# A rotary attention's preparation: rotary products and projection thirds issued between a tile's transposes

**Trace summary.** The page is one execution under the profiler, slowest core; times in us unless marked ns, Lnnn a source line. Parts: engine busy times, 40 slices in busy tenths (PEclk is TensorE's granted clock), DMA queues, the critical chain, the costliest instruction groups (busy, mean ns, idle before and its releaser), DMA issues.

```text
span 2182.4 us, 32588 instructions
## 1 busy us (share of the span) xinstructions
PE 1797.6 (82%) x12810; PEld 784.7 (36%) x12810; DVE 1335.2 (61%) x2790; ACT 1341.1 (61%) x1330; POOL 33.7 (2%) x82
## 2 busy tenths in 40 slices
PE   5867588888888785783977689999999999998388
PEld 4545411111111364552655323333333333332356
DVE  5585700000000465667878888888888888882687
ACT  1013599999999542221756536666666666667266
POOL 2000000000000000110000000000000000000000
PEclk9979799999999896895999879999999999999589
DMA  1000000000000000000000000000000000000100
GB/s 51 1 15 0 0 1 1 1 1 1 1 1 1 6 0 0 1 30 10 1 6 1 1 1 1 1 1 1 1 1 1 1 1 1 1 1 1 39 1 20
DMA packets 10524, 11.10 MB, mean 5 GB/s; under 512 B 1984, under 2 KB 8480, under 8 KB 10400
## 3 DMA queue, kind: packets, MB, share of 16 engines
q1 hardware_dynamic: 10400, 9.36, 1.5%
HBM read 8.25 MB, written 1.05 MB: 4 GB/s over the span
## 4 chain that ended last, share of the span: by engine, by line
PE 54%; ACT 19%; DVE 15%; issue 10%; DMA 0%; DVEq 0%; ACTq 0%; SPq 0%
ACT BIG L1234 14%; PE banks L1113 11%; PE banks L1067 11%; PE banks L1094 10%; PE banks L992 3%; PE banks L976 2%; DVE BIG L1822 2%; PE banks L636 2%; PE banks L826 2%; DVE W4K L2011 2%; PE banks L587 1%; ACT BIG L1323 1%; PE banks L911 1%; PE banks L915 1%; PE banks L801 1%
## 5 line engine op out<-in xcount | busy, mean ns | idle before, releaser
L1349 ACT ACTIVATE probs<-banks 128x1024 f32<-128x1024 f32 x512 | 496.3, 1021 | 265.5 <-PE banks L1094 265.1
L1995 DVE TENSOR_REDUCE W4K<-banks 128x1 f32<-128x512 f32 x944 | 590.3, 684 | 80.7 <-PE banks L1067 76.9
L1234 ACT ACTIVATE BIG<-banks 128x1536 f32<-128x1536 f32 x342 | 459.2, 1591 | 1.4 <-PE banks L664 1.2
L1067 PE MATMUL banks<-BIG 128*128 128x512 f16 x1024 | 352.1, 393 | 14.3 <-DVE W4K L2011 11.7
L1094 PE MATMUL banks<-BIG 128*128 128x512 f16 x1024 | 305.0, 381 | 3.7 <-DVE W4K L2020 2.5
L676 PE MATMUL banks<-BIG 128*32 128x512 f32 x2048 | 274.5, 608 | 6.0 <-DVE W4K L1663 5.6
L1113 PE MATMUL banks<-probs,W4K 128*32 128x512 f32 x2048 | 272.8, 605 | 0.4 <-ACT probs L1349 0.4
L1067 PEld LDWEIGHTS banks<-BIG 128*128 128x128 f16 x1024 | 80.9, 99 | 297.2 <-DVE W4K L1995 210.8
L664 PE MATMUL banks<-BIG 32*128 32x512 f16 x1024 | 134.2, 386 | 61.8 <-ACT BIG L1234 61.8
L1663 DVE COPY W4K<-banks 128x512 f32<-128x512 f32 x16 | 11.1, 692 | 268.0 <-PE banks L676 268.0
L1094 PEld LDWEIGHTS banks<-BIG 128*128 128x128 f16 x1024 | 97.5, 98 | 130.0 <-ACT probs L1349 22.2
(11 more groups left out here) (334 smaller groups left out, 1951.0 us busy)
## 6 DMA issues: line engine op xcount, KB each, us to landing
BIG<-in_m_w SPq DMA_DIRECT2D x2, 1024.0 KB, 5.5
BIG<-W4K SPq DMA_DIRECT2D x64, 1.0 KB
out<-X SPq DMA_DIRECT2D x1, 1024.0 KB, 5.1
a_proj<-in_a_proj SPq DMA_DIRECT2D x16, 1.0 KB
BIG<-in_f_B SPq DMA_DIRECT2D x1, 256.0 KB, 2.9
BIG<-in_f_A SPq DMA_DIRECT2D x1, 256.0 KB, 3.1
a_proj<-in_r_wr SPq DMA_DIRECT2D x1, 256.0 KB, 2.8
W4K<-in_r_br SPq DMA_DIRECT2D x1, 256.0 KB, 3.0
```

Of the source, the lines that this page charges most:

```text
L1067: return pe.matmul(bank, RQ[:, head, tile * P:(tile + 1) * P], RK[:, head, c * CT:(c + 1) * CT], start=True, stop=True)
L1234: act.activation(cprobs[:, m % CRING:m % CRING + w, :], banks[:, m % (2 * CW):m % (2 * CW) + w, :], ACT.Exp, scale=1.0 / (S_COS * S_COS * ...
L1349: act.activation(probs[:, kt % 2, 2 * half:2 * half + 2, :], banks[:, 2 * half:2 * half + 2, :], ACT.Exp, scale=1.0 / (S_ROT * S_ROT * (DH ...
L1995: dve.tensor_reduce(mxp[:, n // MCH % 2, n % MCH:n % MCH + 1], bank, AX, ALU.max).then_inc(ring_taken, 1)
```

**Starting point.**

| what | value |
|---|---|
| median of 3 runs | 2182.89 us (2182.58 to 2184.97) |
| the profiled execution's own time | 2184.48 us |
| its span in the trace | 2182.4 us |
| busy over the span: TensorE matmul, VectorE, ScalarE | 1797.6, 1335.2, 1341.1 us |
| mean granted TensorE clock over the span | 0.922 of full |
| busy from 1175 to 1200 us, inside the preparation: TensorE, VectorE, ScalarE | 19.41, 21.04, 20.22 of 25 us, granted clock 1.00 |

**Task.**

```python
q = (x @ Wq + bq).reshape(B, S, H, Dh)
k = (x @ Wk + bk).reshape(B, S, H, Dh)
v = (x @ Wv + bv).reshape(B, S, H, Dh)
r = (x @ Wr + br).reshape(B, S, H, Dr)
q = jnp.concatenate([q, r], axis=-1)
k = jnp.concatenate([k, r], axis=-1)
scores = jnp.einsum('bqhd,bkhd->bhqk', q * scale, k)
attn = jax.nn.softmax(scores, axis=-1)
out = jnp.einsum('bhqk,bkhd->bqhd', attn, v).reshape(B, S, H * Dh)
```

**Change tried.** On TensorE, the rotary product of the next tile is issued after the second of the four groups of a tile's transposes; before, it was issued ahead of the first group. The 12 projections of the next chunk, issued together between tiles 1 and 2 before, are cut into three thirds of 4, each issued after the third group of tiles 0, 1 and 2. The transposes of the normalised tokens of the chunk after the next are issued after the third group of tile 3. VectorE normalises the first two chunks ahead of the loop, and then the chunk after the next between tiles 2 and 3; it takes q, k and v of the next chunk after tile 3 where it took them between tiles 2 and 3. ScalarE's copies of the normalised transposes move with them. The instructions and their sizes are the same.

```diff
--- before.py
+++ after.py
@@ -1012,15 +1012,19 @@
                 pe.wait_ge(r_taken, c * TPC + (t + 1))
                 pe.matmul(ps[5 + t % 2], rot_xnT[c % 2][:, t * P:(t + 1) * P], r_wr[:, :], start=True, stop=True).then_inc(r_psum, 1)
 
-            def rot_qkv(c):
-                transposed(6, c)
-                if c > 0:
-                    pe.wait_ge(v_ready, 2 * NC + c)
-                for t in range(TPC):
-                    for j in range(3):
-                        mm = pe.matmul(ps[2 + j][:, t * P:(t + 1) * P], rot_xnT[c % 2][:, t * P:(t + 1) * P],
-                                       r_wqkv[:, j * D:(j + 1) * D], start=True, stop=True)
-                mm.then_inc(qkv_psum, 1)
+            def rot_qkv(c, third):
+                if c == NC:
+                    return
+                if third == 0:
+                    transposed(6, c)
+                    if c > 0:
+                        pe.wait_ge(v_ready, 2 * NC + c)
+                for n in range(TPC * third, TPC * third + TPC):
+                    t, j = divmod(n, 3)
+                    mm = pe.matmul(ps[2 + j][:, t * P:(t + 1) * P], rot_xnT[c % 2][:, t * P:(t + 1) * P],
+                                   r_wqkv[:, j * D:(j + 1) * D], start=True, stop=True)
+                if third == 2:
+                    mm.then_inc(qkv_psum, 1)
 
             def rot_transposes(c, t):
                 pe.wait_ge(rstack_ready, c * TPC + (t + 1))
@@ -1031,25 +1035,22 @@
                         mm = pe.transpose(ps[(1, 7)[v % 2]].bitcast(F16)[:, h * P:(h + 1) * P], stack[:, t % 2, 8 * (v % 2) + h, :],
                                           ident16[:, :])
                     mm.then_inc(rT_psum, 1)
+                    if v == 1 and c * TPC + t + 1 < NT:
+                        rotary((c * TPC + t + 1) // TPC, (t + 1) % TPC)
+                    if v == 2:
+                        if t < TPC - 1:
+                            rot_qkv(c + 1, t)
+                        elif c + 2 < NC:
+                            front(6, c + 2)
 
             front(6, 0)
-            rot_qkv(0)
+            for third in range(3):
+                rot_qkv(0, third)
             rotary(0, 0)
+            front(6, 1)
             for c in range(NC):
-                more = c + 1 < NC
-                rotary(c, 1)
-                rot_transposes(c, 0)
-                if more:
-                    front(6, c + 1)
-                rotary(c, 2)
-                rot_transposes(c, 1)
-                if more:
-                    rot_qkv(c + 1)
-                rotary(c, 3)
-                rot_transposes(c, 2)
-                if more:
-                    rotary(c + 1, 0)
-                rot_transposes(c, 3)
+                for t in range(TPC):
+                    rot_transposes(c, t)
             pe.sem_inc(xT_psum, 1)
             pe.wait_ge(rT_act, 4 * NT + 2)
 
@@ -1322,13 +1323,13 @@
                     act.wait_ge(rT_psum, c * (4 * TPC) + (4 * t + v + 1 + 8))
                     act.activation((RQ, RK)[v // 2][:, 8 * (v % 2):8 * (v % 2) + 8, c * CT + t * P:c * CT + (t + 1) * P],
                                    ps[(1, 7)[v % 2]].bitcast(F16).rearrange("p (h t) -> p h t", h=8), ACT.Copy).then_inc(rT_act, 1)
+                    if t == TPC - 1 and v == 2 and c + 2 < NC:
+                        rot_front(c + 2)
 
             rot_front(0)
+            rot_front(1)
             for c in range(NC):
-                rot_copies(c, 0)
-                if c + 1 < NC:
-                    rot_front(c + 1)
-                for t in range(1, TPC):
+                for t in range(TPC):
                     rot_copies(c, t)
             act.sem_inc(xT_ready, 1)
 
@@ -1958,17 +1959,16 @@
                 dve.tensor_copy(rk[:, :, R:2 * R], rq[:, :, 2 * R:3 * R]).then_inc(rstack_ready, 1)
 
             front(6, 0)
+            front(6, 1)
             rot_take(0)
             for c in range(NC):
-                more = c + 1 < NC
-                rot_stack(c, 0)
-                if more:
-                    front(6, c + 1)
-                rot_stack(c, 1)
-                rot_stack(c, 2)
-                if more:
+                for t in range(TPC - 1):
+                    rot_stack(c, t)
+                if c + 2 < NC:
+                    front(6, c + 2)
+                rot_stack(c, TPC - 1)
+                if c + 1 < NC:
                     rot_take(c + 1)
-                rot_stack(c, 3)
             dve.sem_inc(xn_ready, 1)
 
             turn = 0
```

**Predicted.** VectorE was taken to set the preparation's pace, then a closed ring of 5.69 us a tile: fifteen intervals of 85.4 us against 72.8, 12.6 us more, plus about 0.5 for the first tile, giving 2196 us, between 2191 and 2207.

**Outcome.** Slower: a run takes 0.98% more time than it did.

| | before | after |
|---|---|---|
| median of 5 runs each | 2184.22 us | 2205.45 us |
| ratio of after to before, 95% interval | | 1.0098 [1.0084, 1.0112] |
| span in the trace | 2182.4 us | 2203.3 us |
| first transposes of tile 0 to first transposes of tile 15 | 1154.59 to 1227.42 us, 72.83 us | 1154.72 to 1247.71 us, 92.99 us |
| mean granted TensorE clock in that stretch | 0.98 | 0.87 |

The changed kernel is 21 us slower. The 15 intervals between the first transposes of the 16 tiles took 20.16 us more, so nearly all of it lies there.

What follows compares the result with a forecast made beforehand.

Steps and rivals of the forecast that it cites:

- a closed ring between VectorE and TensorE: Preparation: stack, 16 transposes, rotary product and next stack wait on each other in turn; 5.69 us a tile.
- The ring's length: Preparation, per tile: stack 3.60, handover 0.06, transposes 1.07, product 0.91, handover back about 0.05; 5.69 us.
- the sum: Preparation: fifteen tile intervals make 85.4 us where there were 72.8, so 12.6 us more.
- The wait for the projections: VectorE in the preparation: its 2.21 us standstill once a chunk, for 12 projections in one block, would go.
- taking q, k and v and normalising: VectorE in the preparation: both fall into its new 2.1 us standstill and cost nothing; the taking is 1.99 us.
- the case in which the products came early enough: Preparation: about 2.9 us of VectorE's waits a chunk go, some 10 us, giving 2173 us; chance of faster 0.04.
- VectorE setting the pace of the preparation: Preparation before the change: VectorE sets the pace, with a stack of 3.60 us a tile.
- half a microsecond in the first tile: First tile's transposes: after an idle stretch they took 1.72 instead of 1.07 us, so about 0.5 us is added.
- the lower clock: TensorE, idle nearly 2 us a tile, may drop its clock: up to 1.6 us more a tile, 24 us in all.

**Why the prediction was right in its mechanism and short in its size.**

The forecast was 2196 us, between 2191 and 2207; 2205.45 us were measured, against 2184.22 before. The direction and the mechanism held, and the move was 21.2 us where about 13 were forecast.

**The main cause: a closed ring between VectorE and TensorE.** The change issues the next tile's rotary product behind two groups of the present tile's transposes. These wait for this tile's stack (VectorE's building of q, k and r of a tile in fp16 parts), and the next stack waits for that product, so the two engines take turns: stack, 16 transposes, product, stack. VectorE's waits for products in the preparation rose from 3.5 to 30.5 us. With the product alone put back ahead of the transposes, and all else of the change kept, the kernel took 2180.99 us, 24.5 us less. With the product alone moved in the kernel before, it took 2212.46 us. So the place of that one matmul decides the outcome.

**The ring's length was right.** The forecast added stack, handovers, transposes and product, 3.60 + 0.06 + 1.07 + 0.91 + 0.05, to 5.69 us a tile; the nine tiles at a granted clock of 0.94 to 1.00 last 5.68 to 5.69 us, and VectorE stands still for 2.08 us in such a tile where it has nothing else to do. Against 72.83 us from tile 0 to tile 15 before, 15 x 5.69 us give 12.5 us more; the sum had 12.6.

**The wait for the projections went, and bought nothing.** The forecast said that VectorE's wait of 2.21 us a chunk (4 tiles) would vanish, and that taking q, k and v and normalising would hide in its new idle time. Both are so in the trace: the taking follows the stack with no wait, and the tile between two chunks lasts 5.69 us too. But it was a gain only while VectorE could use it: with the product back in its place the change's other parts are worth 0.2% [0.1, 0.3], about 3 us (2180.99 against 2183.89 us). The forecast's price for the case in which the products came early enough was 2173 us, about 8 us too low. It took all of VectorE's waits as a gain, 2.9 us a chunk; with the product put back the second chunk fell from 20.1 to 18.4 us, 1.7 us. VectorE still waited 1.23 us in it for a product, which stands behind a third of the projections and a group of transposes (0.95 and 0.45 us) on TensorE.

**The pace before was read too simply.** The forecast began with VectorE setting the pace of the preparation. In the kernel before, the chain of waits of a chunk (20.12 us from 1182.95 to 1203.07 in its trace) runs on VectorE only through the taking of q, k and v and one stack, 5.6 us; the rest is the projections, groups of transposes, products and ScalarE's copies, for example

```profile
1192.04 1.95 ACT BIG L1323 x2
1194.03 0.62 PE banks L1031 x8
1194.65 0.91 PE banks L1013 x2
1195.57 0.46 PE banks L1031 x8
1196.05 1.95 ACT BIG L1323 x2
```

The sum does not hang on this, as it started from the measured 72.83 us; the price of 2173 us does.

**The step that was mis-sized is the clock.** The sum ran at full clock, but for half a microsecond in the first tile, and the lower clock stood only in the range. In the run it is 7.6 us, 1.5 of them in the first tile, and another 0.7 behind the last tile's first transposes: TensorE stood idle for 0.75 to 2.42 us ahead of the transposes of tiles 1 to 14, and in six of 15 intervals the mean granted clock was 0.59 to 0.79. A tile whose transposes and product ran low took 0.82 and 0.64 us more on the ring; the longest, 7.41 us, took 1.72 us more, a little above the 1.6 us a tile that the forecast named as the most. For all tiles together it named 24 us, and its range had room for 11, without a reason for that share: that the measured time lies inside the range, near its upper end, is in part luck. When matmuls that nobody reads filled these idle stretches, the granted clock stayed at 1.00 in all tiles but the first, each of the other 14 lasted 5.69 us, and the kernel took 2198.49 us, 7.0 less. That is close to the forecast's 2196, which was the price of the ring at full clock.

The Trainium skill, "TensorE: Matmul & The Clock Gate", section "A second HAM failure mode: psum-queue depth-cycling", tells of a kernel in which short idles between groups of matmuls made the clock swing between its two levels. The trace agrees: the mean granted clock falls to 0.59 to 0.79 in six of 15 tiles and, but for the last, is back at 0.97 or more in the tile that follows, with idle stretches of 0.75 to 2.42 us between them. The same page of the Trainium skill, section "Wait — 56ns, not 53.3ns?", gives 106.7 and 55.6 ns from start to start of matmuls of 128 columns at the two levels; for 16 transposes that would be 0.82 us of difference (an estimate by that page). The trace agrees: 1.89 us less 1.07 us is 0.82.

What stays open: why some idle stretches were followed by a tile at full clock and others not. Stretches of 2.38 us stood ahead of a tile of 5.69 us and of one of 7.16 us. In two of the six long tiles the 16 transposes still took 1.07 us and only the product was slower, as in this one of 6.52 us:

```profile
1167.62 1.07 PE banks L1035 x16
1168.68 1.76 PE banks L1013 x2
```

The runs show that filling the idle stretches ends the long tiles behind the first, not which of them would be long.

**What to carry to other kernels.**

Before an instruction is moved later in an in-order list, write down for each engine what its next piece of work waits for: if engine A's next item needs a product that engine B issues only after A's present item, the two can no longer run ahead of each other, and the interval becomes the sum of the parts on that ring, where before part of them overlapped. A wait that is taken away on one of the engines is then worth nothing, as long as the ring is the longest path. And where such a ring makes TensorE idle a part of each round, price its work on the ring at the lower clock for a share of the rounds in the sum itself, not only in the range.

**What the runs showed of the hardware.**

In the changed kernel the granted clock fell again and again in a stage in which TensorE, from the first tile's transposes to the last tile's, was never idle for more than 2.82 us at a stretch, and never for more than 2.42 us before the last of the six long tiles. Full speed is 2.4 GHz and the lower level 1.2 GHz; 16 transposes took 1.07 us at the one and 1.89 us at the other. Added work made a kernel faster: 360 matmuls of 128 columns in TensorE's idle time took it from 2205.45 to 2198.49 us, because the transposes and products on the chain then ran at full clock from the second tile on.
